# Expert results: written by slot and gathered by token, against scattered by GpSimd and loaded as plain rows by SyncE

### What is the reference?

```python
scores = sigmoid(x @ gate_W) * route_scale            # x: (16, 2048, 1024), E = 8 experts
topk_scores, topk_idx = top_k(scores, 2)
topk_w = topk_scores / topk_scores.sum(-1, keepdims=True)
gate_full = einsum('bsk,bske->bse', topk_w, one_hot(topk_idx, E))
h = gelu(einsum('bsd,edh->bseh', x, W1) + b1)         # H = 512
y = einsum('bseh,ehd->bsed', h, W2) + b2
expert_out = einsum('bse,bsed->bsd', gate_full, y)
shared = gelu(x @ Ws1 + bs1) @ Ws2 + bs2
...
x = x + layernorm(ffn(layernorm(x)))
```

### Which lines change?

SyncE's stores of `yev` become indirect DMAs of GpSimd, each two loop tiles after its tile: the row of a slot that holds a token goes to the row choice x 2048 + token of `scr_y`, and that of an unused slot to a row of its own behind those 4096. So the matmul that lists the tokens has a third group of columns, which tells the slots in use, and the last routing step computes from it both the gather list TOK and the new scatter list DST. The two results of a tile of tokens are then two plain blocks of rows. SyncE loads them, and it also loads the residuals and stores the results of the first sequence, which GpSimd did. The residual is added by GpSimd in 12 of the last 16 tiles instead of 8. Constants (`full`) get twice the columns, and DST takes over memory that is free by then; these lines are left out.

```diff
@@ -126,7 +126,7 @@
     scr_xn = [scratch(f"scr_xn{s}", [T, D], BF16) for s in range(NSEQ)]
     scr_xnT = scratch("scr_xnT", [NB, P, DC, FT], BF16)
     scr_e = scratch("scr_e", [18, P, 4096], BF16)
-    scr_y = [scratch(f"scr_y{s}", [TJ * P, D], F32) for s in range(NSEQ)]
+    scr_y = [scratch(f"scr_y{s}", [2 * T + TJ * P, D], F32) for s in range(NSEQ)]
 
     def const(name, a):
         return nc.inline_tensor(np.ascontiguousarray(a, dtype=np.float32), name).ap()
...
@@ -283,8 +288,8 @@
         slf = rt.take("slf", [P, 2, NTILE, 1])
         til = rt.take("til", [P, 2 * NTILE, 1]); rem = rt.take("rem", [P, 2 * NTILE, 1])
         ge = rt.take("ge", [P, 2 * NTILE, TJ4], BF16)
-        ont = rt.take("ont", [P, 2, NTILE, 2, TJ], BF16)
-        tokf = rt.take("tokf", [P, TJ])
+        ont = rt.take("ont", [P, 2 * NTILE, 3, TJ], BF16)
+        dest = rt.take("dest", [P, TJ]); spare = rt.take("spare", [P, TJ]); held = rt.take("held", [P, TJ])
         assert rt.at <= at_hg
 
         pp = [es.enter_context(nc.psum_tensor(f"pp{i}", [P, 1024], F32)) for i in range(4)]
...
@@ -383,14 +388,14 @@
             for i in range(TPF):
                 w.wait_ge(xnrow_out[i], 16 * b)
 
+        def by_dve(i):
+
+            return i < NTILE or i % 4 == 3
+
         def added(w, i):
 
-            if i < NTILE:
-                w.wait_ge(out_ready, i + 1)
-            elif i % 2:
-                w.wait_ge(out_ready, NTILE + (i - NTILE) // 2 + 1)
-            else:
-                w.wait_ge(out_ready_pool, (i - NTILE) // 2 + 1)
+            n = sum(by_dve(k) == by_dve(i) for k in range(i + 1))
+            w.wait_ge(out_ready if by_dve(i) else out_ready_pool, n)
 
         def x1_in(w, q):
 
...
@@ -519,21 +524,56 @@
             sp.dma_start(out=Ws2V[:], in_=scr_e[17].rearrange("p (c n) -> p c n", c=4)).then_inc(ws2_in, 16)
 
 
-            for n in range(NJ):
-                w.wait_ge(y_copied, 2 * (n + 1))
-                sp.dma_start(out=scr_y[n // TJ][(n % TJ) * P:(n % TJ + 1) * P, :], in_=yev[n % 2][:]).then_inc(y_st[n % 2], 16)
+            def load_sum(i):
+                s, t = i // NTILE, i % NTILE
+                y1, y2, landed, _ = sum_bufs(i)
+                last = (s + 1) * TJ
+                for k in range(2):
+                    w.wait_ge(y_st[k], 16 * ((last + 1 - k) // 2))
+                if s == 0:
+                    w.wait_ge(tok_ready, 2)
+                    if i >= 3:
+                        w.wait_ge(y_out_done[i % 3], 16 * (i // 3))
+                    if i >= 2:
+                        w.wait_ge(sum2_ready, i - 1)
+                else:
+                    w.wait_ge(h_acc, NJ)
+                    if t >= 5:
+                        w.wait_ge(y_out_doneL[t % 5], 16 * (t // 5))
+                for k, y in enumerate((y1, y2)):
+                    sp.dma_start(out=y[:], in_=scr_y[s][k * T + t * P:k * T + (t + 1) * P, :]).then_inc(landed, 16)
+
+            def load_x1(i):
+                if i < NTILE:
+                    if i:
+                        added(w, i - 1)
+                    sp.dma_start(out=x1b[:], in_=rows(scr_x1, i)).then_inc(x1b_in, 16)
+                else:
+                    q = i - NTILE
+                    if q >= 5:
+                        added(w, i - 5)
+                    sp.dma_start(out=x1L[q % 5][:], in_=rows(scr_x1, i)).then_inc(x_land[q % 5], 16)
+
+            def store_out(i):
+                added(w, i)
+                done = y_out_done[i % 3] if i < NTILE else y_out_doneL[(i - NTILE) % 5]
+                sp.dma_start(out=rows(y_out, i), in_=sum_bufs(i)[0][:]).then_inc(done, 16)
+
+            load_sum(0)
+            load_sum(1)
+            load_x1(0)
+            for i in range(NTILE):
+                if i + 2 < NTILE:
+                    load_sum(i + 2)
+                store_out(i)
+                if i + 1 < NTILE:
+                    load_x1(i + 1)
             w.wait_ge(h_acc, NJ)
             load_xs(5, xsL[1][:])
-
-            def load_x1(i):
-                q = i - NTILE
-                if q >= 5:
-                    added(w, i - 5)
-                sp.dma_start(out=x1L[q % 5][:], in_=rows(scr_x1, i)).then_inc(x_land[q % 5], 16)
-
             for i in range(3):
                 w.wait_ge(y_out_done[i], 16 * ((NTILE + 2 - i) // 3))
-            w.wait_ge(sum2_ready, NTILE)
+            for i in range(NTILE, NTILE + 5):
+                load_sum(i)
             for i in range(NTILE, NTILE + 5):
                 load_x1(i)
             for i in range(NTILE, NT):
...
@@ -541,10 +581,11 @@
                     b = i // TPF + 2
                     w.wait_ge(sh1_acc, 4 * (b - 1))
                     load_xs(b, xsL[b % 2][:])
-                added(w, i)
-                sp.dma_start(out=rows(y_out, i), in_=sum_bufs(i)[0][:]).then_inc(y_out_doneL[(i - NTILE) % 5], 16)
+                store_out(i)
                 if i + 5 < NT:
                     load_x1(i + 5)
+                if i > NTILE and i + 4 < NT:
+                    load_sum(i + 4)
             for i in range(5):
                 w.wait_ge(y_out_doneL[i], 16 * ((NTILE + 4 - i) // 5))
 
...
@@ -690,26 +731,13 @@
                         gather_x(n)
 
 
-            def load_sum(i):
-                s, t = i // NTILE, i % NTILE
-                y1, y2, landed, _ = sum_bufs(i)
-                last = (s + 1) * TJ
-                for k in range(2):
-                    w.wait_ge(y_st[k], 16 * ((last + 1 - k) // 2))
-                if s == 0:
-                    w.wait_ge(tok_ready, 2)
-                    if i >= 3:
-                        w.wait_ge(y_out_done[i % 3], 16 * (i // 3))
-                    if i >= 2:
-                        w.wait_ge(sum2_ready, i - 1)
-                else:
-                    w.wait_ge(h_acc, NJ)
-                    if t >= 5:
-                        w.wait_ge(y_out_doneL[t % 5], 16 * (t // 5))
-                for y, SL in ((y1, SL1), (y2, SL2)):
-                    pool.indirect_dma_start(out=y[:], out_offset=None, in_=scr_y[s],
-                                            in_offset=bass.IndirectOffsetOnAxis(ap=SL[s][:, t:t + 1], axis=0)
-                                            ).then_inc(landed, 16)
+            def scatter_y(n):
+
+                s = n // TJ
+                w.wait_ge(y_copied, 2 * (n + 1))
+                pool.indirect_dma_start(
+                    out=scr_y[s], out_offset=bass.IndirectOffsetOnAxis(ap=DST[s][:, n % TJ:n % TJ + 1], axis=0),
+                    in_=yev[n % 2][:], in_offset=None).then_inc(y_st[n % 2], 16)
 
             def sum_scale(i):
                 sl = i % 2
...
@@ -720,16 +748,6 @@
                 own.step(pool.tensor_scalar_mul(nmo[:, sl], mvo[:, sl, 0:1], -1.0))
                 own.sync()
                 pool.tensor_tensor(nmo[:, sl], nmo[:, sl], ro[:, sl], ALU.mult).then_inc(ro_ready, 1)
-
-            def load_x1(i):
-                x1_landed(w)
-                if i:
-                    w.wait_ge(out_ready, i)
-                pool.dma_start(out=x1b[:], in_=rows(scr_x1, i)).then_inc(x1b_in, 16)
-
-            def store_out(i):
-                added(w, i)
-                pool.dma_start(out=rows(y_out, i), in_=sum_bufs(i)[0][:]).then_inc(y_out_done[i % 3], 16)
 
             def add_x1(i):
                 q = i - NTILE
...
@@ -741,26 +759,17 @@
             for n in range(NJ):
                 if n + NXG < NJ:
                     gather_x(n + NXG)
+                if n >= 2:
+                    scatter_y(n - 2)
                 i, odd = (n - SUM_AT) // 2, (n - SUM_AT) % 2
-                if -1 <= i < NTILE - 1 and not odd:
-                    load_sum(i + 1)
-                if 0 <= i <= NTILE and odd:
-                    if i < NTILE:
-                        sum_scale(i)
-                    if i >= 1:
-                        store_out(i - 1)
-                    if i < NTILE:
-                        load_x1(i)
-            for i in range(NTILE, NTILE + 4):
-                load_sum(i)
+                if 0 <= i < NTILE and odd:
+                    sum_scale(i)
+            scatter_y(NJ - 2)
+            scatter_y(NJ - 1)
             for i in range(NTILE, NT):
                 sum_scale(i)
-                if i > NTILE and i + 3 < NT:
-                    load_sum(i + 3)
-                if i % 2:
+                if i > NTILE and not by_dve(i - 1):
                     add_x1(i - 1)
-            for i in range(3):
-                w.wait_ge(y_out_done[i], 16 * ((NTILE + 2 - i) // 3))
 
 
         def tensor_program(pe):
...
@@ -918,8 +927,7 @@
 
                 w.wait_ge(ones_ready, s + 1)
                 for kt in range(2 * NTILE):
-                    i = pe.matmul(bank(b0)[:, 0:2 * TJ], onp[:, kt],
-                                  ont[:, kt // NTILE, kt % NTILE].rearrange("p a j -> p (a j)"),
+                    i = pe.matmul(bank(b0)[:, 0:3 * TJ], onp[:, kt], ont[:, kt].rearrange("p a j -> p (a j)"),
```

(47 more changed lines are left out.)

### What does the profiler show before the change?

How to read it: one execution, slowest core, us unless ns; L and a number is a source line. 1 busy time by engine, 2 the same in 40 slices (tenths; PEclk the granted TensorE clock), 3 DMA queues, 4 the chain that set the end, 5 groups by cost and what they waited for, 6 DMA issues and landing times.

```text
span 2652.7 us, 37416 instructions; the slowest of 8 cores (2634.4 to 2652.7 us)
## 1 busy us (share of the span) xinstructions
PE 2499.5 (94%) x12906; PEld 1170.3 (44%) x12906; DVE 1089.0 (41%) x1753; ACT 785.0 (30%) x1242; POOL 460.9 (17%) x732
## 2 busy tenths in 40 slices
PE   4999999999899999999999999999999899989774
PEld 2444444444444444444444444444444455444321
DVE  5576666676111513315133241441422331344366
ACT  3455555554210111201102011010121344444322
POOL 2011111000100101101101011010111222355356
PEclk9999999999999999999999999999999899999877
DMA  9598888612964697795997979875676655798887
GB/s 178 101 139 127 140 142 141 114 57 68 236 181 175 215 244 211 231 234 194 228 246 220 214 228 227 237 258 210 238 269 222 211 179 180 226 278 294 264 277 228
DMA packets 152515, 534.64 MB, mean 202 GB/s; under 512 B 15623, under 2 KB 63367, under 8 KB 121232
## 3 DMA queue, kind: packets, MB, share of 16 engines
q1 hardware_dynamic: 62064, 344.70, 40.0%
q0 software_dynamic: 89984, 185.46, 34.7%
q10 hardware_dynamic: 288, 2.10, 0.2%
HBM read 471.75 MB, written 160.43 MB: 238 GB/s over the span
## 4 chain that ended last, share of the span: by engine, by line
PE 80%; DMA 9%; issue 3%; POOL 3%; DVE 2%; another core or an unknown queue 1%; ACT 1%; SPq 1%; POOLq 0%; DVEq 0%; ACTq 0%
PE pp L943 33%; PE pp L967 16%; PE pp L837 8%; PE pp L881 8%; PE pp L848 4%; PE pp L1071 3%; PE pp L1046 3%; DMA yb<-scr_y,SL 2%; DMA y<-yb 2%; PE pp L774 1%; DMA y<-yb1L 1%; PE pp L856 1%; DMA ring<-scr_w 1%; DMA h2Tin<-scr_h2T 1%
## 5 line engine op out<-in xcount | busy, mean ns | idle before, releaser
L943 PE MATMUL pp<-h2Tin,ring 128*128 128x512 bf16 x4096 | 890.4, 380 | 10.5 <-DMA ring<-scr_w 9.1
L943 PEld LDWEIGHTS pp<-h2Tin,ring 128*128 128x128 bf16 x4096 | 400.9, 98 | 494.9 <-issue 16.4
L1576 ACT ACTIVATE slu<-pp 128x512 f32<-128x512 f32 x256 | 153.2, 598 | 1040.3 <-PE pp L943 1040.3
L967 PE MATMUL pp<-ring,gT 128*128 128x512 bf16 x2048 | 443.4, 379 | 0.0
L1374 DVE TENSOR_TENSOR gT<-slu,pp 128x512 bf16<-128x512 f32 x256 | 176.1, 688 | 579.2 <-PE pp L943 559.0
L967 PEld LDWEIGHTS pp<-ring,gT 128*128 128x128 bf16 x2048 | 199.8, 98 | 239.7
L1386 DVE TENSOR_TENSOR zb<-zb,pp 128x512 f32<-128x512 f32 x64 | 44.0, 688 | 374.2 <-PE pp L967 374.2
L650 POOL TENSOR_SCALAR rz<-mvz 128x1 f32<-128x1 f32 x32 | 7.1, 221 | 913.7 <-DVE mvz L1228 913.6
L1071 PE MATMUL pp<-page,hgT 128*128 x624 | 150.8, 385 | 13.3 <-DMA page<-scr_e 6.7
L1046 PE MATMUL pp<-page,xgT 128*128 x624 | 152.3, 388 | 0.0
L837 PE MATMUL pp<-hT,WdV 128*128 128x512 bf16 x512 | 122.5, 383 | 5.3 <-ACT hT L1482 5.3
(11 more groups left out here) (204 smaller groups left out, 2547.4 us busy)
## 6 DMA issues: line engine op xcount, KB each, us to landing
ring<-scr_w SPq DMA_DIRECT2D x192, 1024.0 KB, 9.3
scr_y<-yev SPq DMA_DIRECT2D x78, 512.0 KB
xr<-x SPq DMA_DIRECT2D x32, 512.0 KB, 11.4
scr_mix<-xr SPq DMA_DIRECT2D x32, 512.0 KB, 4.5
zb<-scr_mix POOLq DMA_DIRECT2D x32, 512.0 KB, 15.1
xb<-x POOLq DMA_DIRECT2D x32, 512.0 KB, 8.6
scr_e<-W POOLq DMA_DIRECT2D x16, 1024.0 KB, 68.3
scr_x<-zb POOLq DMA_DIRECT2D x32, 512.0 KB, 6.5
```

Of the source, the lines that this page charges most:

```text
L943: i = pe.matmul(bank(2 * (fc % 2) + kind), wv[:, kc, (fc % 4) * P:(fc % 4 + 1) * P], src[:, kc, :], start=(kc == 0), stop=(kc == DC - 1))
L967: i = pe.matmul(bank(4 + tt), gT[:, 8 * q + fc, tt * P:(tt + 1) * P], wv[:, fc, :], start=(q == 0 and fc == 0), stop=(q == 3 and fc == 7))
L1576: s.activation(slu[fc % 2][:], bank(2 * (fc % 2)), AF.Silu).then_inc(silu_ready, 1)
```

### How long did it take before?

| what | value |
|---|---|
| time, median of 3 runs | 2658.27 us (2651.18 to 2660.85) |
| time of the profiled execution | 2654.57 us |
| its span, slowest core (of 2634.4 to 2652.7) | 2652.7 us |
| TensorE busy | 2499.5 us, 94% |
| VectorE, ScalarE, GpSimd busy | 41%, 30%, 17% |
| granted TensorE clock, all cores | 0.978 to 0.983 |
| hardware DMA queue q1 | 344.70 MB, 40.0% of 16 engines |
| software DMA queue q0 (GpSimd's) | 185.46 MB, 34.7% of 16 engines |

### What was predicted before the run?

With GpSimd's cycle opened, TensorE (11.6 us of a 13.3 us tile) and the DMA engines (11.7 us) were to bound the loop, DMA the stretch behind. 13 + 7 - 2 = 18 us less: 2640 us, range 2615 to 2662.

### Faster or slower?

Run time went down by 0.7%.

The kernel after took 2642.85 us against 2668.05 us for the kernel before (medians of nine runs each); the ratio is 0.993, with a 95% interval of 0.9901 to 0.9959. The two medians hold some runs in which one die ran at a lower clock, and the ratio leaves those out. It stands for some 19 us. The profiled execution after took 2642.85 us, with cores from 2615.0 to 2641.3 us (before 2654.57 us, and 2634.4 to 2652.7 us).

What follows compares the result with a forecast made beforehand.

Steps and rivals of the forecast that it cites:

- two main terms: Expert loop while the first sequence is summed: 13 us less; behind the loop: 7 us less.
- The step that was too small: Behind the expert loop: GpSimd loses gathers, gains four sums; 1 us a pair, seven pairs, 7 us less.
- The step that was too large: Loop summing the first sequence: GpSimd's cycle opens, 13.3 to 12.5 us a tile, 16 x 0.8 = 13 us less.
- Its reading that GpSimd's waits stood on the chain: Loop with sums: store (4.9 to 6.1 us) and refilling gather (8.0 us), both issued by GpSimd, on the chain.
- The feared way to a slower kernel: Loop: scatters landing later than two tiles stall TensorE 0.5 us in 78 tiles, 39 us, 2679 us; slower: 0.13.
- The small terms: Longer routing step, and last scatters starting later than SyncE's stores: give back some 2 us.

### Why was the prediction right in sum and wrong in its parts?

**The main cause.** The kernel got 0.7% faster, some 19 us, and most of that because GpSimd no longer issues the gathers of the last 16 tiles. The stretch behind the expert loop fell from 143.7 to 130.5 us; the loop, in the part that also sums the first sequence, gave only 4.7 us. With those gathers, and the old sharing of the residual adds, put back into the kernel after, that stretch took 143.0 us again and the kernel 2654.52 us, 0.998 of the kernel before. With the sharing alone put back it took 132.6 us. So the gathers are the cause of some 10 of these 13 us, and the four adds moved to GpSimd bring some 2 us, and only once the gathers are gone: with 12 adds and the gathers on GpSimd the stretch took 157.5 us.

**How the gathers cost so much.** GpSimd's own work for a gather was some 1 us. What cost was its place in the program: before it could issue one, GpSimd waited for the store of an older tile to land, 18.2 us in six waits on the profiled core, and its scales and adds of the next tiles stood behind that wait. The transfer was not the cost: with the old sharing of the adds, GpSimd's gathers landed in 5.7 and 6.5 us (medians on the profiled core) and SyncE's plain loads in 8.1 and 10.5 us, and yet the stretch was 10.4 us shorter with the plain loads. The Trainium skill's page "DMA: Bandwidth & Descriptors", section "Anatomy of one DMA — SWDGE (gpsimd) path", says that the DMA engines do not wait on semaphores: the wait is made by the engine that issues. The trace agrees: with the gathers and 12 adds on GpSimd the chain goes from the store over 0.72 us of issue to the gathers, the next add and the next store, one turn in 10.6 us. SyncE does no arithmetic in this kernel, so in the kernel after the same wait (7.6 to 18.7 us on a core) holds up only other loads and stores. Plain loads issued by GpSimd in the gathers' place were not tried.

**A sum that came out by luck.** The prediction of 18 us less was met, but its two main terms were wrong by 6 and 8 us, one too small and one too large, and the errors cancelled.

**The step that was too small.** The prediction gave the stretch behind the loop 1 us for each pair of tiles, 7 us in all, although it found room down to 13.5 of 15.5 us from the DMA share (the mean busy share of the core's 16 DMA engines) of 0.87; it gave no reason for taking half. The stretch gained 13.1 us, 1.9 us for each of seven pairs, and the DMA share there rose to 0.96: nearly all of the room was used.

**The step that was too large.** The prediction gave the loop with sums, the part of the expert loop in which the first sequence is summed, 0.8 us for each tile of tokens, 13 us; it gained 4.7 us (214.0 to 209.3). Its reading that GpSimd's waits stood on the chain was right, and so was their removal: VectorE waited 28.9 us for expert results instead of 74.5. But the room was mis-sized. The DMA share of 0.88 that it took as the room was a mean over 150 us, which held the end of the loop as well. In stretches of 50 us (medians over eight cores) the share of the kernel before was 0.93, 0.91 and 0.92 from 2330 to 2480 us and 0.78 from 2480 to 2500 us. After, it was 0.95, 0.94 and 0.89. From some 0.92 to some 0.95 there are 3%, an estimate of 7 us in 214 us, not 13 us. The loop had been near the limit of its transfers, and the change moved no byte out of it.

Taking bytes away, in two ways, points to the transfers as the limit. Without the gathers of x in the loop's last 30 tiles, 0.5 of 3.5 MB for each tile of sums, the loop with sums fell from 209.3 to 191.8 us, about TensorE's own pace. Without the residual loads, the same number of bytes in another queue, it fell to 198.0 us. Each of the two takes something else away as well, GpSimd's work in the first and a cycle through one buffer in the second; what they share is the bytes. Whether the DMA engines or the memory behind them set the pace is not shown.

**The feared way to a slower kernel.** The prediction named scatters that land late, and hold up ScalarE's copies out of PSUM and so TensorE, as the way to 2679 us. Half of it came true. On the chain of the kernel after the scatter stands with 9 to 14 us, and ScalarE waited 30.0 us for it. Its place in GpSimd's program, two loop tiles late, delayed it little: before 61 of the 78 scatters GpSimd stood waiting for ScalarE's copy. And the late landing was not the cause of the small gain: with plain stores from ScalarE in its place the loop with sums took 208.4 us instead of 209.3, and loads of residuals and results stood on the chain with 10 to 19 us. The chain named the transfer that came last, and with that one made quick, others came last. The Trainium skill's page "DMA: Bandwidth & Descriptors", section "Issuing engines are not separate DMA queues", says that transfers issued by any engine run on the same 16 DMA engines and interleave; that the plain stores of another engine left the loop's time as it was agrees with it.

**The small terms.** The prediction let the longer routing and the later last scatters give back 2 us; they can't be told from the spread. The loop without sums, where the second sequence's routing runs, took 212.1 us after and 214.2 before, and 212 to 216 us in all kernels tried. The last copy out of PSUM came some 8 us after the last expert matmul instead of some 2 us, but with plain stores, where that was under 1 us, the stretch behind the loop took 130.0 us against 130.5 us, so the delay cost nothing there.

### What carries over to other kernels?

A transfer that must wait for another to land belongs on an engine with no arithmetic of its own to hold up. Here that was done by turning GpSimd's indirect transfers round: the scatter, whose wait is on work just done, is GpSimd's, and the reads with buffer waits are plain. Before counting on freed waits, look at the DMA share in short stretches of the stage itself. In this loop, at 0.91 to 0.93 in stretches of 50 us, removed waits came back as longer transfers, and fewer bytes helped; behind the loop, at 0.83 and 0.90 in such stretches, removed waits gave 13 us. No sharp limit between the two is shown: two cores with 0.92 and one with 0.94 in the second of those stretches gained 5 to 16 us as well. The transfer that a chain names in a crowded stage can be the last of many slow ones; replacing it alone gained 0.9 us here, against 11 to 18 us for 14% fewer bytes in each tile of sums.

### What did the runs show of the hardware?

The DMA engines at a share of 0.96 moved 296 GB/s in the loop with sums and 306 GB/s behind it on one core, with all eight cores at work. A share does not stand for one rate: from 2330 to 2430 us it was 0.95 at 302 GB/s in the kernel after and 0.80 at 274 GB/s without the late gathers (medians over eight cores), and from 2500 to 2550 us one core of the kernel after moved 337 GB/s at a share of 1.00. An indirect scatter of 128 rows of 4 KB kept GpSimd 1.05 us (mean of 78), the same as a gather of 2 KB rows (1.02 us before), and it took 9 to 14 us to land where it stood on the chain of the loaded loop. That four more adds on GpSimd could turn from a gain of 2 us into a loss of 14.5 us (143.0 to 157.5 us), by nothing but the gathers that stand in the same program and wait for the added tiles' stores, was not expected.
